# Attention kernel: the product with the values one block later, turned halves copied to SBUF by ScalarE and split there by GpSimd and VectorE

**Profile.** One profiled execution on the slowest core, in us unless ns is written; L12 is line 12 of the kernel. 1 busy time (PEld: TensorE's weight loads), 2 busy tenths in 40 slices (PEclk: granted clock), 3 DMA queues, 4 the chain that ended last, 5 costly groups with the idle time before them and its releaser, 6 DMA issues. The chain is left out here.

```text
span 4978.6 us, 76259 instructions
## 1 busy us (share of the span) xinstructions
PE 4070.7 (82%) x22680; PEld 2645.4 (53%) x22680; DVE 2788.6 (56%) x2974; ACT 2573.8 (52%) x4464; POOL 2107.8 (42%) x1714
## 2 busy tenths in 40 slices
PE   7999997997787777777878777787877778778787
PEld 6787786885444444444444444444444444444332
DVE  2202204444666666566666666666656666666599
ACT  2101102434555655565666555655655656566587
POOL 5454450002444444444454444444444444444353
PEclk9999998998888988888889888988888888898898
DMA  4222224777766667776676676666667676666797
GB/s 131 81 74 80 80 67 173 287 291 216 130 120 130 132 124 143 151 135 122 129 135 123 144 155 128 131 126 131 130 137 156 131 133 125 127 135 131 231 345 265
DMA packets 1556548, 736.36 MB, mean 148 GB/s; under 512 B 1366769, under 2 KB 1415921, under 8 KB 1554161
## 3 DMA queue, kind: packets, MB, share of 16 engines
q1 hardware_dynamic: 1504944, 706.99, 61.6%
q10 hardware_dynamic: 51264, 25.18, 1.7%
HBM read 237.02 MB, written 159.39 MB: 80 GB/s over the span
## 5 line engine op out<-in xcount | busy, mean ns | idle before, releaser
L836 PE MATMUL vt_ps<-pt_hi,v_sb 128*64 128x512 f16 x4096 | 783.9, 466 | 559.5 <-DMA pt_lo<-half_lo 399.6
L997 DVE TENSOR_REDUCE neg_max<-s_ps 128x1 f32<-128x1024 f32 x1024 | 1201.9, 1214 | 64.9 <-PE s_ps L762 38.9
L1063 POOL CAST half_hi<-probs 128x1024 f16<-128x1024 f32 x384 | 398.2, 1037 | 1627.2 <-ACT probs L930 1627.2
L896 ACT ACTIVATE pt_hi<-g_ps 128x512 f16<-128x512 f32 x640 | 380.8, 595 | 1078.4 <-PE g_ps L791 1078.2
L762 PE MATMUL s_ps<-k_sb,q_in 64*128 64x512 f32 x6144 | 885.7, 420 | 56.6 <-issue 36.6
L989 DVE SCALAR_TENSOR_TENSOR pt_lo<-g_ps,pt_hi 128x512 f16<-128x512 f32 x640 | 437.9, 684 | 864.3 <-ACT pt_hi L896 864.3
L1066 POOL TENSOR_TENSOR half_lo<-probs,half_hi 128x1024 f16<-128x1024 f32 x384 | 818.9, 2132 | 30.7
L762 PEld LDWEIGHTS s_ps<-k_sb,q_in 64*128 64x128 f32 x6144 | 555.5, 192 | 256.2 <-issue 134.5
L836 PEld LDWEIGHTS vt_ps<-pt_hi,v_sb 128*64 128x64 f16 x4096 | 254.2, 128 | 815.4 <-issue 733.3
L930 ACT ACTIVATE t_probs<-s_ps,neg_max 128x1024 f32<-128x1024 f32 x384 | 427.3, 1113 | 249.2 <-DVE neg_max L997 249.0
L836 PE MATMUL vt_ps<-pt_lo,v_sb 128*64 128x512 f16 x2048 | 484.3, 460 | 0.0
(11 more groups left out here) (105 smaller groups left out, 6524.9 us busy)
## 6 DMA issues: line engine op xcount, KB each, us to landing
q_scr<-q_sb SPq DMA_DIRECT2D x128, 512.0 KB, 2.9
q_in<-q_scr SPq DMA_DIRECT2D x128, 512.0 KB, 4.1
x_in<-x SPq DMA_DIRECT2D x63, 1024.0 KB, 8.0
p_scr<-proj SPq DMA_DIRECT2D x128, 256.0 KB, 2.4
p_in<-p_scr SPq DMA_DIRECT2D x32, 1024.0 KB, 7.4
out<-o SPq DMA_DIRECT2D x32, 1024.0 KB, 5.2
xq_in<-x SPq DMA_DIRECT2D x31, 1024.0 KB, 5.7
k_sb<-k_scr SPq DMA_DIRECT2D x16, 1024.0 KB, 6.5
```

Source lines behind the costliest of these rows:

```text
L836: mm = nc.tensor.matmul(v_ps[own, :], v_sb[:, p, mt, v, own], pt[:, p % 2, hh, mt, :], start=(mt == 0 and n == 0), stop=(mt == MT - 1 and ...
L896: nc.scalar.mul(pt_hi[place(p, k, half)], g_ps.rearrange("p (t n) -> p t n", n=P), P_SCALE).then_inc(gt_hi_done, 1)
L997: nc.vector.tensor_reduce(neg_max[:, k % 4:k % 4 + 1], slot(phase, p, k)[:, :], AX.X, ALU.max, negate=True).then_inc(max_done, 1)
L1063: nc.gpsimd.tensor_copy(half_hi[:, buf, :], probs_at(p, k)).then_inc(half_hi_done[buf], 1)
```

**Starting point.**

- time, median of 3 runs: 4979.79 us (4978.93 to 4992.52)
- profiled execution, its own time: 4980.36 us
- its span: 4978.6 us
- TensorE (PE) busy: 4070.7 us (82%)
- VectorE (DVE) busy: 2788.6 us (56%)
- ScalarE (ACT) busy: 2573.8 us (52%)
- GpSimd (POOL) busy: 2107.8 us (42%)
- mean granted TensorE clock: 0.904
- share of the DMA engines, main queue: 61.6%

**Task.**

```python
Q = _conv(x, Wq, 1); K = _conv(x, Wk, r); V = _conv(x, Wv, r)
# 8 heads of DK = 64 channels; n = 4096 queries, nr = 1024 keys
attn = jnp.einsum('bhnd,bhmd->bhnm', Qh, Kh) * scale + bias
attn = jax.nn.softmax(attn, axis=-1)
out = jnp.einsum('bhnm,bhmd->bhnd', attn, Vh)
p = _conv(out, Wproj, 1)
# p: batch norm over (batch, h, w); y = x + p; then layer norm over channels
```

**Change tried.** The product with the values of a block runs one block later than before in its last part and one slot later in the others: part 0 comes after the third group of scores of the next block, part 1 after the fourth, part 2 after the first group of the block after that, where VectorE's scaling (`o_sb`) follows it. The projection is cut in two halves on either side of the second group of scores. Both halves of unit 7 are turned into `vt_ps` (before: one into `vt_ps`, one into `g_ps`). ScalarE no longer writes `pt_hi` from PSUM: it copies the turned half, scaled, as float32 back to the place in SBUF that it came from (`turned_half`), after which the bank is free; GpSimd makes `pt_hi` from it and VectorE `pt_lo`. Before, ScalarE and VectorE both read the bank. The DMA queue's order is changed to match, and the waits of the exponentials of units 1, 3 and 7 are now on VectorE's `pt_lo`. The diff, without the semaphores' declarations and two lines of the DMA queue's order that are moved:

```diff
...
@@ -646,6 +647,10 @@
         def probs_at(p, k):
             return t_probs[:, (3 * p + TURNED[k]) % 2] if k in TURNED else probs[:, (NM * p + MOVED[k]) % 2]
+        def turned_half(p, k, half):
+            return probs_at(p, k)[:, half * HM * P:(half + 1) * HM * P]
         def every_chunk(eng, chunk):
             for c in range(2):
                 chunk(c, c % SLOTS)
@@ -694,8 +699,18 @@
                         before = there(pair - 1, PAIRS)
                         c1, p1 = pair_at(c, p, 1)
                         if before:
+                            move_hi(c1, p1, 5)
+                            move_hi(c1, p1, 6)
                             move_lo(c1, p1, 5)
-                            move_hi(c1, p1, 6)
+                            move_lo(c1, p1, 6)
+                        if there(pair, PAIRS):
+                            move_hi(c, p, 0)
+                            move_lo(c, p, 0)
+                        cc, mo = tile_at(c, p)
+                        if there(cc * CT + mo, TILES):
+                            sp.wait_ge(proj_done, cc * CT + mo + 1)
+                            sp.sem_inc(loads, 1)
+                            sp.dma_start(p_scr[cc, mo], proj[:, :]).then_inc(proj_stored, 16)
                         if there(pair + 1, PAIRS):
                             wait(sp, scores_ready, PU * pair)
                             sp.sem_inc(loads, 1)
...
@@ -718,19 +731,10 @@
                             else:
                                 sp.sem_inc(v_landed[vp], 32)
                         if there(pair, PAIRS):
-                            move_hi(c, p, 0)
-                        cc, mo = tile_at(c, p)
-                        if there(cc * CT + mo, TILES):
-                            sp.wait_ge(proj_done, cc * CT + mo + 1)
-                            sp.sem_inc(loads, 1)
-                            sp.dma_start(p_scr[cc, mo], proj[:, :]).then_inc(proj_stored, 16)
-                        if there(pair, PAIRS):
-                            move_lo(c, p, 0)
                             move_hi(c, p, 2)
                             move_lo(c, p, 2)
                             move_hi(c, p, 4)
                             move_lo(c, p, 4)
-                            move_hi(c, p, 5)
                 q_load(0, 0)
                 k_load(0, 0)
@@ -787,36 +791,37 @@
                 def turn(p, k, half, bank):
                     for i in range(HM):
-                        m = half * HM + i
                         mm = nc.tensor.transpose(bank[:, i * P:(i + 1) * P],
-                                                 probs_at(p, k)[:, m * P:(m + 1) * P], ident[:, :])
+                                                 turned_half(p, k, half)[:, i * P:(i + 1) * P], ident[:, :])
                     return mm
-                def turn_v(pair, p):
-                    pe.wait_ge(exp_done, PU * pair + 8)
-                    wait(pe, o_done, pair)
-                    turn(p, 7, 0, v_ps).then_inc(v_turned, 1)
+                def turn_v(pair, p, half):
+                    if half == 0:
+                        pe.wait_ge(exp_done, PU * pair + 8)
+                        wait(pe, o_done, pair)
+                    else:
+                        pe.wait_ge(v_copied, 2 * pair + 1)
+                    turn(p, 7, half, v_ps).then_inc(v_turned, 1)
                 def turn_g(pair, p, n):
-                    k, half = ((1, 0), (1, 1), (3, 0), (3, 1), (7, 1))[n]
+                    k = (1, 1, 3, 3)[n]
+                    if n:
+                        pe.wait_ge(g_copied, 4 * pair + n)
                     pe.wait_ge(exp_done, PU * pair + k + 1)
-                    if n < 4:
-                        wait(pe, gt_lo_done, 5 * pair + n)
-                    turn(p, k, half, g_ps).then_inc(g_turned, 1)
-                def o_proj(cc, mo):
+                    turn(p, k, n % 2, g_ps).then_inc(g_turned, 1)
+                def o_proj(cc, mo, half):
                     pe.wait_ge(w_lo_done, CT)
                     wait(pe, proj_done, cc * CT + mo)
-                    for kt in range(CT):
+                    for kt in (2 * half, 2 * half + 1):
                         pe.wait_ge(o_lo_done, CP * cc + kt + 1)
                         for n, (w, a) in enumerate(((wp_hi, o_hi), (wp_lo, o_hi), (wp_hi, o_lo))):
                             mm = nc.tensor.matmul(g_ps[:, :], w[:, kt, mo * P:(mo + 1) * P],
                                                   a[:, o_slot(cc, kt), :],
                                                   start=(kt == 0 and n == 0), stop=(kt == CT - 1 and n == 2))
-                    mm.then_inc(proj_sum, 1)
+                    if half:
+                        mm.then_inc(proj_sum, 1)
                 def pv(c, p, part):
                     pair = CP * c + p
@@ -825,10 +830,10 @@
                         for buf, n in enumerate(moved_by(c, p)):
                             pe.wait_ge(hi_moved[buf], 16 * n)
                             pe.wait_ge(lo_moved[buf], 16 * n)
-                        pe.wait_ge(vt_lo_done, pair + 1)
-                        pe.wait_ge(gt_lo_done, 5 * pair + 4)
+                        pe.wait_ge(t_lo_done, 6 * pair + 5)
+                        pe.wait_ge(v_copied, 2 * pair + 2)
                     if part == 1:
-                        pe.wait_ge(gt_lo_done, 5 * pair + 5)
+                        pe.wait_ge(t_lo_done, 6 * pair + 6)
                     for mt in range(*PARTS[part]):
                         for n, (v, pt) in enumerate(((0, pt_hi), (1, pt_hi), (0, pt_lo))):
                             for hh in range(2):
@@ -852,49 +857,67 @@
                     for p in range(CP):
                         pair = CP * c + p
                         cc, mo = tile_at(c, p)
-                        projects, multiplies = there(cc * CT + mo, TILES), there(pair - 1, PAIRS)
+                        n = cc * CT + mo
+                        here, projects, multiplies = there(pair, PAIRS), there(n, TILES), there(pair - 1, PAIRS)
                         c1, p1 = pair_at(c, p, 1)
-                        for b in range(PU // 2):
-                            if there(PU * pair + 2 * b, UNITS) or there(PU * pair + 2 * b - 1, UNITS):
-                                scores(c, p, b, phase)
-                            if b == 0 and projects:
-                                if there(pair - 2, PAIRS):
-                                    pe.wait_ge(spread_done, pair - 1)
-                                o_proj(cc, mo)
-                            if b == 0 and multiplies:
-                                turn_v(pair - 1, p1)
-                            if b == 1 and multiplies:
-                                if projects:
-                                    pe.wait_ge(proj_done, cc * CT + mo + 1)
-                                elif there(pair - 2, PAIRS):
-                                    pe.wait_ge(spread_done, pair - 1)
-                                else:
-                                    pe.wait_ge(gt_lo_done, 5 * (pair - 1) + 4)
-                                turn_g(pair - 1, p1, 4)
-                            if b > 1 and there(pair, PAIRS):
-                                turn_g(pair, p, 2 * b - 3)
-                            if b and multiplies:
-                                pv(c1, p1, b - 1)
-                            if b in (1, 2) and there(pair, PAIRS):
-                                turn_g(pair, p, 2 * b - 2)
-                            if b == 3 and multiplies:
-                                pe.wait_ge(gt_lo_done, 5 * pair + (4 if there(pair, PAIRS) else 0))
-                                spread_inv(pair - 1)
+                        c2, p2 = pair_at(c, p, 2)
+                        if here or multiplies:
+                            scores(c, p, 0, phase)
+                        if there(pair - 2, PAIRS):
+                            pv(c2, p2, 2)
+                        if projects:
+                            if there(pair - 2, PAIRS):
+                                pe.wait_ge(spread_done, pair - 1)
+                            o_proj(cc, mo, 0)
+                        if multiplies:
+                            turn_v(pair - 1, p1, 0)
+                        if here:
+                            scores(c, p, 1, phase)
+                        if multiplies:
+                            turn_v(pair - 1, p1, 1)
+                        if projects:
+                            o_proj(cc, mo, 1)
+                        if here:
+                            if projects:
+                                pe.wait_ge(proj_done, n + 1)
+                            elif there(pair - 2, PAIRS):
+                                pe.wait_ge(spread_done, pair - 1)
+                            elif multiplies:
+                                pe.wait_ge(g_copied, 4 * pair)
+                            turn_g(pair, p, 0)
+                        if here:
+                            scores(c, p, 2, phase)
```

(149 more changed lines are left out.)

**After the run.** The edit saved 11.5% of the run time.

The changed kernel takes 4412.48 us (median of 4 runs, 4405.96 to 4419.23) against 4985.44 us before, measured beside it: a ratio of 0.885 (95% interval 0.883 to 0.887), 573 us less. The prediction was 4390 us in 4250 to 4620.

What follows compares the result with a forecast made beforehand. TensorE's in-order stream was taken as the bound: block 27.0 - 4.2 (stop) - 2.65 (low clock) + 2.2 (new waits) = 22.4 us. Saving 4.6 us times 128, 590 us, gave 4390 us, range 4250 to 4620.

Steps and rivals of the forecast that it cites:

- The path: Attention stage: no engine is full, so TensorE's in-order stream bounds each block of 27.0 us.
- The place: TensorE's order: stop after the first scores; the product moves two groups of scores later, when the transfers have long landed.
- The stop of 4.2 us per block: TensorE, almost without work for 4.2 of 5.0 us, waits for the last DMA-transposed half before the product; should go.
- The low clock, 2.65 us per block: TensorE after the stop: 5.3 us at granted clock 0.50 lose about 2.65 us per block; should go.
- The new waits, 2.2 us per block: TensorE at 20 us beside two engines at 17 to 18 in fixed order: 2.2 us of added waits per block.
- The bank that is free after one copy: PSUM bank of the turned half: free after one copy instead of copy and VectorE's 0.68 us; no separate gain given.
- The way to slower: GpSimd handoffs stall VectorE before a row maximum, 4 us twice per block: block 28.2 us, 5130 us; slower 0.04.

**Why the prediction was right.**

The main cause of the 573 us: TensorE's in-order stream no longer stops in each block for the last half that a DMA transposes, and no longer runs at a low clock after it. With the product moved one slot later, with VectorE's scaling and the order of two jobs on GpSimd but nothing else of the change, the kernel took 4445 us against 4972 (527 us less). With the stop filled with useless matmuls, while the wait stayed, it took 4785 us against 4969 (184 us less), which is about the low clock's part. GpSimd's two jobs were not swapped in a run of their own.

**The path.** The prediction took TensorE's order as the bound of the block, since no engine was full. That held: VectorE went from 63% to 85% busy in the stage and GpSimd from 47% to 80%, and the block still shrank from 26.87 to 22.44 us.

The place was told wrong, though: the prediction has the stop after the first scores and the product two groups of scores later; in the kernels the stop is behind the second group, and the product's first part comes behind the third, one group later. That was enough.

**The stop of 4.2 us per block.** Gone: it was 326.6 us in 74.4 blocks before, 4.4 us each, and is 0.0 after. The prediction did not see that the DMA queue's order, a detail of the same change, could remove half of it, and half of the low clock's cost, without the product's move. With that order alone the kernel took 4576 us (396 us less); the stop fell to 2.2 us per block and TensorE's busy part by 0.87 us. With the product late, the old order cost nothing (4445 us with it, 4439 with the new one, ratios to the kernel before of 0.894 both). The two are substitutes, so the sum, which has the stop once, was not harmed.

**The low clock, 2.65 us per block: mis-sized.** The prediction took half of a single stretch of 5.3 us at 0.50. In the block behind that one the product's matmuls were back at full speed after 2.5 us (2532.89 to 2535.4). Over the stage, TensorE's busy part fell from 21.13 to 19.33 us per block with the same instructions, so the low clock had cost 1.80 us; the run with the filled stop put it at 1.7.
The Trainium skill, "TensorE: Matmul & The Clock Gate", section "HAM oscillation — how this bites in real kernels", says that a loop that waits for a DMA each time round can start each round at half clock, and takes the cost as half of the throttled time. The trace agrees in kind: 0.50 for 5.3 us behind a stop of 4.2 us.

**The new waits, 2.2 us per block: about right, without a working.** The prediction put this number on the block and did not add it up. TensorE's idle part was 5.74 us, of which 4.39 were the stop, and is 3.11: so 1.76 us of new idle time. It stands where the handoffs are: 1.10 us for the projection's copy, which the prediction named, and 0.90 for VectorE's scaling, which it did not; the 0.82 us for the last turned half were 0.78 before, and other waits lost 0.3. 26.87 - 4.39 - 1.80 + 1.76 = 22.44 us; the prediction had 27.0 - 4.2 - 2.65 + 2.2 = 22.35. It took 0.85 us too much off for the clock and put 0.44 too much on for new waits, and the rest of the error was in the stop and in the length of the block. That these nearly cancel is luck: the total came closer than its parts.

**The bank that is free after one copy.** The prediction counted this as a help without a price. The copy to SBUF was run only together with the halved projection and both halves of unit 7 in the product's bank. With the product in its old place the three gave 4944 us against 4969, half a per cent; on top of the later product they gave 4412 against 4439 us (0.885 against 0.894 of the kernel before). They remove the one stop of 2.2 us that the later product leaves between two turnings (an idle part of 2.73 us), and bring three shorter ones (3.11 us). TensorE is idle longer, yet the block is 0.2 us shorter, since the clock stays at 0.99 where it was 0.95 and the work takes 19.33 instead of 19.91 us.

**The way to slower**, stalls of VectorE behind GpSimd of 4 us twice per block, did not come: VectorE's waits for GpSimd's casts are 230 us in 102 blocks, 2.3 us a block, in 320 pieces of at most 1.0 us. What the prediction missed is that both engines would be slower: VectorE's low part takes 1.07 us in the mean where it was 0.68, since it now reads two SBUF operands while GpSimd works, and GpSimd's casts of the split take 1.50 where they took 1.04. Per block VectorE came to 18.9 us busy where 17 to 18 were expected, and GpSimd to 18.1 where 16.3 were. TensorE's 0.90 us for VectorE's scaling may hold some of that; no run parts it.

Open: the new DMA order moves both the load of 512 KB and the transpose of unit 6's low part; which of the two shortens the stop was not parted. It is not VectorE's splits (of units 2 and 6, the latter in front of it), which take 1.46 us in the mean with either order. Nor was the halved projection run without the copy-back, so the shares of the two in the last per cent are not known.

**What to carry to other kernels.**

When one consumer in a fixed order stops for the last of several transfers, look for both ways out, a later place for the consumer and an earlier place for that transfer; try the cheaper one first, and don't add their gains. Take the cost of a low clock as a mean over many blocks, not from one. A few short stops can be cheaper than one long one of less total time: here 3.11 us in short stops made a block 0.2 us shorter than 2.73 us in one, as the clock stayed up.

**What the runs showed of the hardware.**

Of a VectorE operation with two SBUF inputs and an operation of GpSimd that overlap, one took longer than by itself. Order of time in the kernel after, VectorE and GpSimd:

```profile
2514.44 0.68 POOL L1110 CAST pt_hi<-t_probs 128x512 f16<-128x512 f32 x1 [0.33 <-ACT t_probs L920]
2515.15 0.69 DVE L1001 TENSOR_TENSOR pt_lo<-t_probs,pt_hi 128x512 f16<-128x512 f32 x1 [0.50 <-POOL pt_hi L1110]
2515.76 1.22 DVE L1016 SCALAR_TENSOR_TENSOR half_lo<-probs,half_hi 128x1024 f16<-128x1024 f32 x1
2515.94 1.95 POOL L1076 CAST half_hi<-probs 128x1024 f16<-128x1024 f32 x1 [0.82 <-ACT probs L948]
```

VectorE's low part took 0.69 us while GpSimd was idle; over the stage it took 1.07 in the mean and 1.52 at most. GpSimd's cast, 1.04 us by itself, took 1.95 when it began inside VectorE's split, and the split kept its 1.22. In the kernel before it was the other way round: VectorE's split began inside an operation of GpSimd (2525.22, GpSimd's from 2524.85) and took 2.00 us, and GpSimd's kept its 1.29. In these pairs the one that began second paid. The maxima, with one PSUM input, stayed at 1.21 us in the mean in both kernels. The Trainium skill, "SBUF — State Buffer", section "Who interferes with whom", says that an instruction of VectorE with two SBUF inputs contends with one of GpSimd that reads SBUF, and that `tensor_reduce` never does; these numbers agree.

With the product later alone, a stop of 2.22 us was followed by matmuls at the lower of the clock's two levels in two of the three blocks looked at (the scores' twelve matmuls in 2.25 instead of 1.66 us), and the granted clock of the stage was 0.95. In the changed kernel, whose regular stops are of about 1.1 us and less, it was 0.99.
